# The expert weights' splitting loads and stores issued on GpSimd's queue

## What was changed

The loads into the two raw buffers and the stores of the split pairs are issued by GpSimd itself instead of SyncE: the first two loads ahead of its other work, then the store of item i and the load of item i + 2 right after item i is split. SyncE's calls of them are dropped, and its wait for the last stores stays. The two pairs of semaphores are taken outside the phase.

```diff
--- before.py
+++ after.py
@@ -772,7 +772,7 @@
         masked = c.sem("masked")
     else:
         mask_set, pair_ready, prep_own = c.sem("mask_set"), c.sem("pair_ready"), c.sem("prep_own")
-        raw_in, pair_out = ([c.sem(f"{n}{p}") for p in range(2)] for n in ("raw_in", "pair_out"))
+        raw_in, pair_out = scr["raw_in"], scr["pair_out"]
         buffers = Arena(spare)
         raws = [buffers.take([P, 2048]) for _ in range(2)]
         prepared = [buffers.take([P, 2, 2048], F16) for _ in range(2)]
@@ -844,6 +844,19 @@
                                            pattern=[[0, len(own)], [0, heads_in], [1, P]], channel_multiplier=-1
                                            ).then_inc(masked, 1)
                 return
+
+            def raw_load(i):
+                src, n, dst, scale, integer = prep[i]
+                raw = raws[i % 2][:, 0:n].rearrange("p (c f) -> p c f", c=src.shape[1])
+                pool.dma_start(raw.bitcast(I32) if integer else raw, src).then_inc(raw_in[i % 2], 16)
+
+            def pair_store(i):
+                src, n, dst, scale, integer = prep[i]
+                pool.wait_ge(pair_ready, i + 1)
+                pool.dma_start(dst, prepared[i % 2][:, :, 0:n]).then_inc(pair_out[i % 2], 16)
+
+            raw_load(0)
+            raw_load(1)
             pool.memset(idm[:], 0.0).then_inc(mask_set, 1)
             pool.memset(cmq[:], 0.0).then_inc(mask_set, 1)
             pool.memset(cmk[:], 0.0).then_inc(mask_set, 1)
@@ -873,6 +886,9 @@
                 steps += 1
                 pool.wait_ge(prep_own, steps)
                 pool.tensor_tensor(pair[:, LOW], raw, pair[:, HIGH], ALU.subtract).then_inc(pair_ready, 1)
+                pair_store(i)
+                if i + 2 < len(prep):
+                    raw_load(i + 2)
 
         @block.sync
         def _(sp):
@@ -885,22 +901,7 @@
                     sp.dma_start(Q6[s][at:at + 1, p0:p0 + 2, :], nrow[G % 2][2 * e:2 * e + 2, :]
                                  ).then_inc(nrow_in[G % 2], 16)
 
-            def raw_load(i):
-                src, n, dst, scale, integer = prep[i]
-                if i >= 2:
-                    sp.wait_ge(pair_ready, i - 1)
-                raw = raws[i % 2][:, 0:n].rearrange("p (c f) -> p c f", c=src.shape[1])
-                sp.dma_start(raw.bitcast(I32) if integer else raw, src).then_inc(raw_in[i % 2], 16)
-
-            def pair_store(i):
-                src, n, dst, scale, integer = prep[i]
-                sp.wait_ge(pair_ready, i + 1)
-                sp.dma_start(dst, prepared[i % 2][:, :, 0:n]).then_inc(pair_out[i % 2], 16)
-
             shift_rows(0)
-            if not causal:
-                raw_load(0)
-                raw_load(1)
             late = [(hb, e) for hb in range(FIRST_LOADS, SLOTS) for e in range(2)]
             for G in range(G_ALL):
                 if G + 1 < G_ALL:
@@ -911,12 +912,7 @@
                     if G % 2 == 0:
                         sp.wait_ge(p_ready, G * NU)
                     heads.load(sp, G // 2 + SLOTS - 1, G % 2, qk, mask)
-                if not causal:
-                    if 3 <= G < len(prep) + 3:
-                        pair_store(G - 3)
-                    if 2 <= G - 1 < len(prep):
-                        raw_load(G - 1)
-                elif 4 <= G < 12:
+                if causal and 4 <= G < 12:
                     k, half, part = (G - 4) // 4, (G - 4) // 2 % 2, slice((G - 4) % 2 * 1024, (G - 4) % 2 * 1024 + 1024)
                     sp.dma_start(scr["ew_to"][:, 5, k, half, part], scr["ew"][5, k, :, half, part]
                                  ).then_inc(scr["ew_in"], 16)
@@ -2510,6 +2506,7 @@
         hist = kept.enter_context(nc.sbuf_tensor("hist", [P, 2, E_N], BF16))
         ones = kept.enter_context(nc.sbuf_tensor("ones", [P, P], BF16))
         ew_in = kept.enter_context(nc.semaphore("ew_in"))
+        raw_in, pair_out = ([kept.enter_context(nc.semaphore(f"{n}{p}")) for p in range(2)] for n in ("raw_in", "pair_out"))
         xs_out = [kept.enter_context(nc.semaphore(f"xs_out{p}")) for p in range(4)]
         with ExitStack() as walled:
             wall = walled.enter_context(nc.sbuf_tensor("wall", [P, E_N * EW], F16))
@@ -2527,7 +2524,7 @@
                   {"wk": chunks(a["wk0"]), "wq": chunks(a["wq0"]), "wv": chunks(a["wv0"]), "bk": a["bk0"], "bq": a["bq0"],
                    "bv": a["bv0"].partition_broadcast(P), "mask": a["mask"]},
                   {"x_src": a["x"], "c_src": a["ctxT"], "qk": qk0, "mask": mask}, vall, heads, pk, w16)
-            phase("a0", phase_attention, False, {"qk": qk0, "mask": mask}, vall, oall, heads, Arena(wall, arena.at), spare, prep)
+            phase("a0", phase_attention, False, {"qk": qk0, "mask": mask, "raw_in": raw_in, "pair_out": pair_out}, vall, oall, heads, Arena(wall, arena.at), spare, prep)
             phase("t1", phase_second,
                   {"wk": chunks(a["wk1"]), "wq": chunks(a["wq1"]), "wv": chunks(a["wv1"]), "wo": chunks(a["wo0"]),
                    "bo": a["bo0"].partition_broadcast(P), "lng": a["g1"], "lnb": a["be1"]},
```

## What the kernel has to compute

```python
x = x + _L0_xattn_ref(ctx, ctx, _layernorm(x), mask, Wk, bk, Wv, bv, Wq, bq, Wo, bo)
    # scores = q k^T / 4, softmax over 512 keys, times v, times Wo
x = x + _L0_ffn_ref(_layernorm(x), ...)
    # causal attention, then top 2 of 8 experts: gelu(xf @ w1[e] + b1[e]) @ w2[e] + b2[e]
x = x + _L1_xattn_ref(_layernorm(x), ctx, Wq, bq, Wk, bk, Wv, bv)
x = x + _L1_ffn_ref(_layernorm(x), w_gate, w_up, w_down)   # int32 weights / 127, silu(gate) * up
```

## Where the time went without the edit

| | us |
|---|---|
| time, median of 3 runs | 2008.49 (2003.16 to 2012.6) |
| span of the profiled execution | 2013.7 |
| TensorE busy | 1744.5 (87%) |
| VectorE busy | 1293.3 (64%) |
| ScalarE busy | 1100.5 (55%) |
| GpSimd busy | 569.9 (28%) |
| load of w1 or w2 (L893, 1 MB), issue to landing | 12.0 |
| store of a split pair (L898, 1 MB), issue to landing | 9.2 |

### One profiled run, no edit

How to read it: one execution, slowest core, us unless ns; L and a number is a source line. 1 busy time by engine, 2 the same in 40 slices (tenths; PEclk the granted TensorE clock), 3 DMA queues, 4 the chain that set the end, 5 groups by cost and what they waited for, 6 DMA issues and landing times. The chain is left out here.

```text
span 2013.7 us, 40185 instructions
## 1 busy us (share of the span) xinstructions
PE 1744.5 (87%) x13889; PEld 1069.4 (53%) x13890; DVE 1293.3 (64%) x2298; ACT 1100.5 (55%) x2105; POOL 569.9 (28%) x479
## 2 busy tenths in 40 slices
PE   7669888999897999996884999999997569999987
PEld 4322222222673444443763888888886236555555
DVE  6478888996565777773684555555553467777743
ACT  6338877888352777775431444444442345555541
POOL 5233999540430233333475000000001322222000
PEclk9779999999897899998775999999998789999999
DMA  6533666430342121104233111111112311111000
GB/s 190 149 111 116 201 203 201 140 98 1 112 122 89 45 79 57 49 28 189 100 109 128 39 48 46 47 47 47 47 47 79 133 42 53 53 53 52 22 11 22
DMA packets 103812, 171.44 MB, mean 85 GB/s; under 512 B 16105, under 2 KB 78209, under 8 KB 99841
## 3 DMA queue, kind: packets, MB, share of 16 engines
q1 hardware_dynamic: 96960, 151.88, 23.7%
q0 software_dynamic: 6144, 16.79, 2.6%
q10 hardware_dynamic: 576, 1.05, 0.1%
HBM read 103.34 MB, written 61.87 MB: 82 GB/s over the span
## 5 line engine op out<-in xcount | busy, mean ns | idle before, releaser
L1101 DVE TENSOR_REDUCE a_nm<-a_psS 128x2 f32<-128x1024 f32 (+1 forms) x384 | 434.1, 1175 | 56.4 <-PE a_psS L951 45.4
L1081 ACT ACTIVATE a_prob<-a_psE 128x512 f32<-128x512 f32 (+2 forms) x660 | 337.1, 562 | 104.7 <-PE a_psE L973 101.0
L973 PE MATMUL a_psE<-wall 50*128 50x512 f16 (+3 forms) x1024 | 282.3, 349 | 31.1 <-DMA wall<-a_nrow 19.0
L951 PE MATMUL a_psS<-wall 49*128 49x512 f16 (+4 forms) x1024 | 265.5, 361 | 33.1 <-DVE a_nm L1101 14.2
L1711 ACT ACTIVATE rows<-ex_psH,ex_b 128x256 f32<-128x256 f32 x312 | 130.8, 470 | 217.2 <-PE ex_psH L1742 217.2
L1742 PE MATMUL ex_psH<-ex_xT,wall 128*128 128x256 f16 x1872 | 232.7, 275 | 7.4 <-issue 4.0
L1756 PE MATMUL ex_psY<-wall,ex_hl 128*128 x1872 | 229.9, 273 | 1.4 <-DVEq L1658 0.4
L973 PEld LDWEIGHTS a_psE<-wall 50*128 50x128 f16 x1024 | 75.0, 95 | 262.6 <-ACT a_prob L1081 108.5
L1742 PEld LDWEIGHTS ex_psH<-ex_xT,wall 128*128 x1872 | 182.7, 98 | 34.7 <-issue 12.9
L1756 PEld LDWEIGHTS ex_psY<-wall,ex_hl 128*128 128x128 f16 x1872 | 179.0, 98 | 32.4 <-issue 11.1
L1669 DVE CAST ex_hl<-rows 128x512 f16<-128x512 f32 x156 | 66.7, 427 | 183.0 <-ACT rows L1711 181.2
(11 more groups left out here) (281 smaller groups left out, 3090.8 us busy)
## 6 DMA issues: line engine op xcount, KB each, us to landing
s_qk<-wall SPq DMA_DIRECT2D x32, 512.0 KB, 3.5
wall<-s_qk SPq DMA_DIRECT2D x128, 128.0 KB
xall<-in_w SPq DMA_DIRECT2D x16, 1024.0 KB, 12.0
s_ew<-xall SPq DMA_DIRECT2D x16, 1024.0 KB, 9.2
wall<-s_ew SPq DMA_DIRECT2D x14, 1024.0 KB, 10.1
rows<-s_xs SPq DMA_DIRECT2D x39, 256.0 KB, 2.7
s_ys<-ex_yo SPq DMA_DIRECT2D x39, 256.0 KB, 2.2
t_xin<-in_x SPq DMA_DIRECT2D x16, 512.0 KB, 5.4
```

Source lines behind the costliest of these rows:

```text
L951: last = pe.matmul(psS[:, bank, col:col + n], Q6[s][at:at + SROWS, pr, t * P:(t + 1) * P], K6[s][at:at + SROWS, pr, 0:n], start=True, stop ...
L973: last = pe.matmul(psE[unit % NE][:, col:col + w], K6[s][at:at + EROWS, pr, t * P:(t + 1) * P], Q6[s][at:at + EROWS, pr, S - w:S], start=T ...
L1081: act.activation(prob_of(unit)[:, 0:w], psE[unit % NE][:, 0:w], ACT.Exp, scale=ESC).then_inc(p_ready, 1)
L1101: dve.tensor_reduce(nm[G % NM_BUF][:, t, :, i], psS[:, at:at + 2, 0:n], axis=AX.X, op=ALU.max, negate=True).then_inc(s_free, 1)
```

## Expected

The prediction took TensorE, together with VectorE and ScalarE, to set the first attention phase's pace, with TensorE waiting for a small row transfer. Removing about 16.5 us of wait gave 2008.5 - 16.5 = 1992 us, range 1978 to 2012.

## On the chip

Run time went up by 0.72%.

| | before | changed |
|---|---|---|
| time, median of 7 runs each, us | 2011.3 | 2024.88 |
| lowest to highest, us | 2003.16 to 2016.7 | 2017.25 to 2030.98 |
| ratio, with its 95% interval | | 1.0072 [1.005, 1.0093] |
| span of the profiled execution, us | 2013.7 | 2019.0 |

What follows compares the result with a forecast made beforehand.

Steps and rivals of the forecast that it cites:

- some 16.7 us: First attention phase, 175 to 335 us: 112 TensorE pieces missing against the quiet rate, 112/268 x 40 us, taken as the gain.
- the quiet rate: First attention phase without weight traffic: 268 TensorE pieces in 40 us, against 236 to 238 while expert weights are moved.
- The step that failed: First attention phase: with large transfers off SyncE's queue, nearly all of TensorE's wait for the negated-maxima row goes, 16.7 us.
- The cost on GpSimd: Added issuing in the first attention phase: eight w1, eight w2, six smaller items make some 330 us, ending near 465 us.
- the way to the slow side that was thought the strongest: GpSimd's issuing costs twice the estimate, its chain passes the phase's end at about 502 us: 2025 us; slower given 0.11.
- The other way named: TensorE's wait is due to shared DMA engines, not the queue's order: time stays near 2008 us; same given 0.27.
- a quiet group: A group of heads in the first attention phase without weight traffic: about ten VectorE pieces, taken to last 10.5 us.
- the sum: Whole kernel: 2008.5 us less 16.5 us, from TensorE pieces missing in the first attention phase, gives 1992 us.

## Afterwards

### Why the prediction was wrong

Main cause of the outcome: the loads and stores, issued on GpSimd's queue at GpSimd's own pace, fell 1 to 4 us ahead of the group's small row transfer, where SyncE had issued them 4 to 5 us behind it. The row is not shielded by being on another queue: it landed 6 to 7.7 us after its issue in the worst groups, 2.2 us without traffic. TensorE waited 24.8 us for rows instead of 16.6, and ran at half clock for 51.0 us instead of 19.3. The phase took 404 us instead of 388, the kernel 2024.9 instead of 2011.3. With nothing changed but that each store, and the load behind it, waits for a given row to land, the kernel took 2013.5 us beside a before of 2009.4, and TensorE's busy time in the phase fell from 350.6 back to 340.5 us. That the moment counts is shown for transfers issued by GpSimd only: with SyncE issuing them ahead of the row, and GpSimd's scaling left out, the kernel took 2011.5 us beside a before of 2010.5. And the wait for a row also slows GpSimd's transfers down as a whole (they end at 467 us and not at 393), which no run set apart.

Point by point:

- That TensorE waits for the row, and that some 16.7 us could be won there, was right. With the weight loads left out of the changed kernel it took 1991.0 us, 18.4 under the kernel before beside it, and the phase went at the quiet rate.
- The step that failed: "With the large transfers on another queue it no longer stands behind them in order, and I expect nearly all of this wait to go". A row issued with nothing large ahead of it on its own queue still reached TensorE after 7.0 us, and its first packet started when GpSimd's 2 MB were nearly through. The late landing before the change was read as the order of one queue; what the runs show in its place is the backlog of the shared engines, which holds a row of another queue as well. The Trainium skill says in "DMA: Bandwidth & Descriptors", section "Queues, rings and completion order", that an engine turns to another ring only after a whole packet, typically 9 to 17 descriptors. The trace shows a longer wait than one such turn: spread over 16 engines the store's 128 rows are 8 each, and the row began after all of them and 191 of the load's 256 packets, some 12 an engine on average.
- The cost on GpSimd was sized too high: 2 us for a load of 256 rows, 8 us for one of 1024 rows, 1 us for a store were estimated from 0.96 us for another kind of issue. Measured were 0.72 to 0.74 us for the first, 0.92 us for the second (0.94 and 0.95 us for the very first two) and 0.63 us for a store, and GpSimd was done at 393 us and not at 465. So the way to the slow side that was thought the strongest, GpSimd's chain running past the phase, did not happen.
- The other way named, that the wait is due to the shared engines, was the right mechanism with the wrong time, "near 2008 us". It took the transfers to stay where they were in the group. Nobody holds them there any more: an item takes GpSimd 13.3 us, a quiet group 10.8, and a stalled group lasts until the large ones are through. So from 180 to 234 us groups came in pairs of 15.8 and 10.8 us, which are two items of GpSimd, with the next issue just ahead of a row again; later the pairs were less regular, but over the eleven groups from 180 to 329 us a group took 13.5 us on average. That is about GpSimd's pace.
- The clock was not in the sum. Of the 16 us, 10.1 are the same multiplies taking longer, 5.9 are idle time. After an idle wait of 3.46 us the granted clock was 0.50, 1.2 GHz, for the next 4 us.
- One reading was off without harm: a quiet group was taken to last 10.5 us; 37 VectorE pieces in 40 us, at ten a group, are 10.8, and the groups of the trace come 10.8 us apart. The sum does not use it.

What stays open: on SyncE's own queue it made no difference whether the large transfers went ahead of the row or behind it (2011.5 and 2013.6 us, GpSimd's scaling left out), on GpSimd's queue 2027.8 against 2011.9 us. So position and queue act together, and the cause of that is not known. With the large ones ahead, rows were only 0.4 us later on average on GpSimd's queue (6.0 against 5.6 us among those above 4.2), TensorE's waits for them came to 25.8 against 19.7 us, and the half clock was granted for 55.6 against 31.9 us. GpSimd issued up to 0.9 us later, that is nearer to the row, and the w2 loads also moved in other pieces: 1024 packets of 1 KB on SyncE's queue, 256 of 4 KB on GpSimd's. Nor does the length of a wait alone tell whether the half clock follows: in all the traces the seven waits for a row of 2.7 to 3.5 us were followed by it, and of the shorter ones some were (1.53 and 1.67 us) and some were not (2.34 and 2.46 us). No run set the wait and the clock apart.

### What to carry to other kernels

Moving large transfers to another issuing engine does not get a small, urgent one past them; before counting on it, look in the trace for a small transfer with nothing ahead of it on its own queue and see when it lands. What helps is how many bytes are under way when it is issued: half the bytes took the wait from 24.8 to 1.1 us. An engine whose in-order program issued large transfers at a less harmful moment was also a timer; when the issue moves to an engine with its own pace, tie it to the consumer's rhythm with a semaphore.

### What the runs showed of the hardware

- In the changed kernel, but for the first two, GpSimd's issue of a 1 MB load cost 0.72 to 0.74 us for 256 rows of 4 KB and 0.92 us for 1024 rows of 1 KB: four times the rows for a fourth more, and less than the 0.96 us median of its indirect issues of 128 rows. Its store's first packet started 1.2 us after the issue began (258.30 to 259.50 us).
- A short stall can cost twice, by the idle time and by the half clock after it: waits of 2.7 and 3.46 us were both followed by a stretch of 0.50 granted clock (from 268.9 to 271 and from 188 to 192 us).
- The heads' loads, two of whose four parts repeat 16 rows by a leading broadcast of two, went through about two of the 16 engines: after the large ones were through at 279 us their 4 KB packets, 0.16 us each, came at 12 a us until 285 us. This is as the Trainium skill has it in "DMA: Bandwidth & Descriptors", section "Why a DMA increments its semaphore by 16 and not by 1": the number of engines must divide the slowest dimension of both sides, here 2.
- Issued behind the heads' loads, a 1 MB store landed after 9.2 us in the kernel before (median), and the last 16 of the 128 packets of one started 2.0 us after the 112 others; issued by GpSimd when the heads' loads were through, it landed after 4.7 us (median). That the 16 belong to the two engines of the heads' loads is inferred from their number, and no run set these loads' share in the loss apart.
- A load of 1024 rows of 1 KB moved as 1024 packets of 1 KB when SyncE issued it and as 256 of 4 KB when GpSimd did.
